# Attention statistics by aggregation and GpSimd's power, and a new order of last steps

### What is the reference?

```python
x = x + attn_a(_layernorm(x))   # qkv = x @ W_qkv + b; scores / scale * band mask of 64; out = scores @ v; layer norm of out * ln_w + ln_b
x = x + ffn(_layernorm(x))      # logits = x @ Wg + bg; top 2 of 8 experts; gelu(x @ W1 + b1) @ W2 + b2, mixed by gates
x = x + attn_b(_layernorm(x))   # 16 heads of linear attention with relu features and decay; out @ W_o.T + b_o
x = x + ffn(_layernorm(x))
```

```python
def _layer_norm(h, w, b):
    mu = jnp.mean(h, axis=-1, keepdims=True)
    var = jnp.var(h, axis=-1, keepdims=True)
    return (h - mu) * jax.lax.rsqrt(var + LN_EPS) * w + b
qkv = x @ W_qkv + b_qkv
q, k, v = jnp.split(qkv, 3, axis=-1)
scores = jnp.einsum('bid,bjd->bij', q, k) / scale
scores = scores * _band_mask(T, ATTN_SPAN, x.dtype)[None, :, :]
out = jnp.einsum('bij,bjd->bid', scores, v)
return _layer_norm(out, ln_w, ln_b)
```

### What was edited?

In attention, `moments` gives way to `bn_aggr` for every tile and one addition of epsilon on VectorE, and one `pow` with -0.5 on GpSimd (`roots`); the statistics of x have two places, so that the normalisation of x of the next group uses those of the step before and stands behind the measuring of the group after. The steps from G on are written out, with masks ahead of statistics, the residual split in two parts and logits stored at other places. In the linear attention the last output product stands ahead of the turning of rows of group 5 on TensorE, and the copy that feeds it ahead of the normalisation on ScalarE. The diff, with its context shortened:

```diff
@@ -277,8 +277,21 @@
...
             zeros = sb("zeros", [P, ROW], c=c)
-            st = sb("a_st", [P, 3 * GT, 6], c=c)
+            st = sb("a_st", [P, 4 * GT, 6], c=c)
             shift = sb("a_shift", [P, GT], c=c)
+            mean_var = sb("a_mean_var", [P, 4 * GT, 2], c=c)
+            var_eps = sb("a_var_eps", [P, 4 * GT], c=c)
+            rsq = sb("a_rsqrt", [P, 4 * GT], c=c)
+            minus_half = sb("a_minus_half", [P, 4 * GT], c=c)
+            def of_x(g):
+                return 3 * GT * (g % 2)
+            def span(g):
+                return (0 if g + 2 < G and g % 2 == 0 else 2 * GT if g == G + 2 else 3 * GT if g == 1 else GT,
+                        GT if g == 0 else 2 * GT if g == 2 else 4 * GT if g + 2 < G and g % 2 else 3 * GT)
 
...
@@ -289,6 +302,7 @@
...
             s_dve = sem("a_dve_steps")
+            s_power, s_var, s_rsq = sem("a_exponent"), sem("a_variances"), sem("a_rsqrts_ready")
             s_rows = sem("a_rows")
...
@@ -418,7 +432,7 @@
...
                         act.activation(rows1[:, g % 2, t, :], x_sb[:, g * GT + t, :], ACT.Identity,
-                                       scale=rs[:, 2 * GT + t:2 * GT + t + 1], bias=shift[:, t:t + 1]).then_inc(s_rows1, 1)
+                                       scale=rsq[:, 2 * GT + t:2 * GT + t + 1], bias=shift[:, t:t + 1]).then_inc(s_rows1, 1)
 
...
@@ -438,27 +452,34 @@
...
                 act.wait_ge(s_b, 16 * 6)
-                for g in range(G + 3):
-                    if g < G:
-                        take_q_k(g)
+                for g in range(G):
+                    take_q_k(g)
                     if g >= 3:
...
                         copy_rows(g + 1)
-                    if g < EXPERTS:
-                        round_weights(g, 0)
-                    if 1 <= g <= G:
+                    round_weights(g, 0)
+                    if g >= 1:
                         take_out(g - 1, 0)
...
                         take_turned(g - 3)
-                    if 1 <= g <= G:
+                    if g >= 1:
                         take_out(g - 1, 2)
                         take_out(g - 1, 3)
-                    if g < EXPERTS:
-                        round_weights(g, 1)
+                    round_weights(g, 1)
+                take_out(G - 1, 0)
+                take_out(G - 1, 1)
+                normalise_1(G - 3)
+                take_out(G - 1, 2)
+                take_out(G - 1, 3)
+                take_turned(G - 3)
+                normalise_1(G - 2)
+                take_turned(G - 2)
+                normalise_1(G - 1)
+                take_turned(G - 1)
 
...
@@ -472,7 +493,7 @@
...
                     for t in range(GT):
-                        steps.did(dve.bn_stats(st[:, t, :], x_sb[:, g * GT + t, :]))
+                        steps.did(dve.bn_stats(st[:, of_x(g) + t, :], x_sb[:, g * GT + t, :]))
 
...
@@ -486,22 +507,25 @@
...
 
-                def moments_of(lo, hi):
+                def variances(lo, hi):
 
                     steps.wait()
-                    moments(dve, steps, hi - lo, of=st, at=lo)
+                    for i in range(lo, hi):
+                        steps.did(dve.bn_aggr(mean_var[:, i, :], st[:, i, :]))
+                    steps.wait()
+                    dve.tensor_scalar(var_eps[:, lo:hi], mean_var[:, lo:hi, 1], LN_EPS, None, ALU.add).then_inc(s_var, 1)
 
...
                     for t in range(GT):
-                        dve.tensor_scalar(rows[:, g % 2, t, :], x_sb[:, g * GT + t, :], mean[:, t:t + 1], rs[:, t:t + 1],
+                        dve.tensor_scalar(rows[:, g % 2, t, :], x_sb[:, g * GT + t, :], mean_var[:, of_x(g) + t, 0:1], rsq[:, of_x(g) + t:of_x(g) + t + 1],
                                           ALU.subtract, ALU.mult).then_inc(s_rows, 1)
...
 
-                    dve.scalar_tensor_tensor(shift[:, :], mean[:, 2 * GT:3 * GT], -1.0, rs[:, 2 * GT:3 * GT],
+                    dve.scalar_tensor_tensor(shift[:, :], mean_var[:, 2 * GT:3 * GT, 0], -1.0, rsq[:, 2 * GT:3 * GT],
                                              ALU.mult, ALU.mult).then_inc(s_sh, 1)
...
@@ -509,19 +533,22 @@
...
                     for t in range(GT):
-                        dve.tensor_scalar(n_sb[:, t, :], o_sb[:, g % 2, t, :], mean[:, GT + t:GT + t + 1], rs[:, GT + t:GT + t + 1],
+                        dve.tensor_scalar(n_sb[:, t, :], o_sb[:, g % 2, t, :], mean_var[:, GT + t, 0:1], rsq[:, GT + t:GT + t + 1],
                                           ALU.subtract, ALU.mult).then_inc(s_n, 1)
 
-                def last_rows(g):
+                def last_out_rows(g):
 
...
                     for t in range(GT):
-                        dve.scalar_tensor_tensor(n_sb[:, t, :], o_sb[:, g % 2, t, :], mean[:, GT + t:GT + t + 1], lw[:, :],
+                        dve.scalar_tensor_tensor(n_sb[:, t, :], o_sb[:, g % 2, t, :], mean_var[:, GT + t, 0:1], lw[:, :],
                                                  ALU.subtract, ALU.mult).then_inc(s_n, 1)
+                def last_residual(g):
                     for t in range(GT):
                         dve.wait_ge(s_n, GT * g + t + 1)
-                        dve.scalar_tensor_tensor(x_sb[:, g * GT + t, :], n_sb[:, t, :], rs[:, GT + t:GT + t + 1], x_sb[:, g * GT + t, :],
+                        dve.scalar_tensor_tensor(x_sb[:, g * GT + t, :], n_sb[:, t, :], rsq[:, GT + t:GT + t + 1], x_sb[:, g * GT + t, :],
                                                  ALU.mult, ALU.add).then_inc(s_res, 1)
...
@@ -561,7 +588,7 @@
...
                     for t in range(GT // 2, GT):
-                        dve.tensor_scalar(rows1[:, g % 2, t, :], x_sb[:, g * GT + t, :], mean[:, 2 * GT + t:2 * GT + t + 1], rs[:, 2 * GT + t:2 * GT + t + 1],
+                        dve.tensor_scalar(rows1[:, g % 2, t, :], x_sb[:, g * GT + t, :], mean_var[:, 2 * GT + t, 0:1], rsq[:, 2 * GT + t:2 * GT + t + 1],
                                           ALU.subtract, ALU.mult).then_inc(s_last_rows, 1)
...
@@ -578,7 +605,8 @@
...
                 measure_x(0)
-                moments_of(0, GT)
+                variances(0, GT)
+                dve.wait_ge(s_rsq, 1)
                 front(0)
...
@@ -586,50 +614,79 @@
...
                 measure_x(1)
-                moments_of(0, GT)
+                variances(3 * GT, 4 * GT)
                 dve.wait_ge(s_cst, 16)
                 dve.wait_ge(s_b, 16 * 6)
-                for g in range(G + 3):
-                    if g + 1 < G:
-                        front(g + 1)
+                for g in range(G):
                     if g + 2 < G:
                         measure_x(g + 2)
-                    if 4 <= g < G + 2:
+                    if g >= 4:
                         keep_logits(g - 4)
-                    if 2 <= g < G + 2:
+                    if g >= 2:
                         measure_out(g - 2)
-                    lo = 0 if g + 2 < G else GT if g < G + 2 else 2 * GT
-                    hi = 3 * GT if g >= 3 else 2 * GT if g >= 2 else GT
                     if g >= 4:
                         dve.wait_ge(s_rows1, GT * (g - 3))
-                    moments_of(lo, hi)
+                    variances(*span(g))
+                    if g + 1 < G:
+                        dve.wait_ge(s_rsq, g + 2)
+                        front(g + 1)
+                    if g >= 2:
+                        dve.wait_ge(s_rsq, g + 3)
+                        out_rows(g - 2)
                     if g >= 3:
                         shift_of_residual()
-                    if g == G + 2:
-                        last_normalise()
-                        keep_logits(g - 4)
-                    if 2 <= g < G + 1:
-                        out_rows(g - 2)
-                    elif g == G + 1:
-                        last_rows(g - 2)
-                    if g < G:
-                        take_v(g)
-                    if 1 <= g <= G:
+                    take_v(g)
+                    if g >= 1:
                         masked(g - 1, 0)
...
                         left(g + 1)
-                    if 1 <= g <= G:
+                    if g >= 1:
                         masked(g - 1, 2)
                         masked(g - 1, 3)
-                    if 2 <= g < G + 2:
+                    if g >= 2:
                         measure_residual(g - 2)
+                keep_logits(G - 4)
+                measure_out(G - 2)
+                masked(G - 1, 0)
+                masked(G - 1, 1)
+                dve.wait_ge(s_rows1, GT * (G - 3))
+                variances(*span(G))
+                masked(G - 1, 2)
+                dve.wait_ge(s_rsq, G + 3)
+                shift_of_residual()
+                last_out_rows(G - 2)
+                masked(G - 1, 3)
+                last_residual(G - 2)
+                measure_residual(G - 2)
+                measure_out(G - 1)
+                dve.wait_ge(s_rows1, GT * (G - 2))
+                variances(*span(G + 1))
+                dve.wait_ge(s_rsq, G + 4)
+                shift_of_residual()
```

(54 more changed lines are left out.)

### Where does the old version spend its time?

The page is one execution under the profiler, slowest core; times in us unless marked ns, Lnnn a source line. Parts: engine busy times, 40 slices in busy tenths (PEclk is TensorE's granted clock), DMA queues, the critical chain, the costliest instruction groups (busy, mean ns, idle before and its releaser), DMA issues. The chain is left out here.

```text
span 988.4 us, 19973 instructions
## 1 busy us (share of the span) xinstructions
PE 853.3 (86%) x5560; PEld 764.8 (77%) x5560; DVE 594.3 (60%) x1557; ACT 438.2 (44%) x875; POOL 514.6 (52%) x352
## 2 busy tenths in 40 slices
PE   4898997637999999999428998999379999999994
PEld 4798997625999999999427777998259999999993
DVE  7787665684555555555236564874945555555552
ACT  2445554233555555555213332344435555555552
POOL 1356755004777777877502331110057877777873
PEclk9899998657999999999859999998589999999997
DMA  9644446582444444444353003333824444444443
GB/s 304 231 163 157 151 156 222 197 303 60 69 76 77 77 78 70 78 77 77 38 149 86 1 1 141 137 121 114 303 61 71 78 77 79 80 79 75 80 67 37
DMA packets 80771, 111.12 MB, mean 112 GB/s; under 512 B 15200, under 2 KB 67040, under 8 KB 80160
## 3 DMA queue, kind: packets, MB, share of 16 engines
q0 software_dynamic: 27264, 37.82, 23.9%
q1 hardware_dynamic: 42528, 69.93, 20.2%
q10 hardware_dynamic: 10880, 2.11, 1.2%
HBM read 62.62 MB, written 47.22 MB: 111 GB/s over the span
## 5 line engine op out<-in xcount | busy, mean ns | idle before, releaser
L1043 POOL DMA_INDIRECT m_xg<-row_table,m_idx x142 | 159.7, 1125 | 142.0 <-issue 74.7
L1151 DVE TENSOR_TENSOR m_ht_lo<-m_ht,m_ht_hi 128x512 fp32r<-128x512 f32 x142 | 98.4, 693 | 147.8 <-ACT m_ht L1101 147.8
L1100 ACT ACTIVATE m_ht_hi<-bank 128x512 fp32r<-128x512 f32 x142 | 85.1, 599 | 207.8 <-PE bank L1202 207.8
L1050 POOL DMA_INDIRECT sum<-m_y_sc,m_idx x71 | 115.6, 1628 | 45.9 <-SPq L1073 24.5
L1050 POOL DMA_INDIRECT out_x<-m_y_sc,m_idx x71 | 114.0, 1606 | 41.1 <-SPq L1073 22.3
L247 PE MATMUL bank<-w_hi,m_xt_hi 128*128 x284 | 102.3, 442 | 1.1 <-ACT m_xt_hi L1087 1.1
L247 PE MATMUL bank<-w_hi,m_ht_hi 128*128 x568 | 102.0, 302 | 1.5 <-ACT m_ht_hi L1100 1.5
L1135 DVE TENSOR_TENSOR m_h<-bank,m_b 128x512 f32<-128x512 f32 x142 | 97.1, 684 | 5.6 <-PE bank L252 5.5
L1145 DVE TENSOR_TENSOR m_y<-bank,m_b 128x256 f32<-128x256 f32 x142 | 60.3, 425 | 58.3 <-PE bank L252 57.4
L252 PE MATMUL bank<-w_hi,m_ht_lo 128*128 x568 | 90.6, 281 | 0.0
L252 PE MATMUL bank<-w_hi,m_xt_lo 128*128 x284 | 90.3, 399 | 0.0
(11 more groups left out here) (207 smaller groups left out, 1642.1 us busy)
## 6 DMA issues: line engine op xcount, KB each, us to landing
a_stage<-in_w SPq DMA_DIRECT2D x16, 512.0 KB, 4.2
w_low<-a_stage SPq DMA_DIRECT2D x16, 512.0 KB, 2.9
m_w_lo<-w_low SPq DMA_DIRECT2D x4, 2048.0 KB, 15.1
w_lo<-w_low SPq DMA_DIRECT2D x2, 2560.0 KB, 9.8
a_x_sb<-in_x SPq DMA_DIRECT2D x8, 512.0 KB, 9.8
sum<-a_x_sb SPq DMA_DIRECT2D x8, 512.0 KB, 2.9
row_table<-a_rows_sb SPq DMA_DIRECT2D x8, 512.0 KB, 3.6
m_b<-in_b SPq DMA_DIRECT2D x2, 2048.0 KB, 7.2
```

The costliest lines, as they stand in the source:

```text
L1043: pool.indirect_dma_start(xg[s % RING][:, :], None, table, bass.IndirectOffsetOnAxis(idx[:, s:s + 1], 0)).then_inc(s_g[s % RING], 16)
L1050: pool.indirect_dma_start(total, bass.IndirectOffsetOnAxis(idx[:, s:s + 1], 0), y_sc[s % RING][:, :], None, compute_op=ALU.add).then_inc(s ...
L1100: act.activation(ht_hi[:, :, :], in_bank, ACT.Gelu).then_inc(f_ghi, 1)
L1151: dve.tensor_tensor(ht_lo[:, :, :], ht[:, :, :], ht_hi[:, :, :].bitcast(F32), ALU.subtract).then_inc(f_glo, 1)
```

### How long did it take before?

| | before |
|---|---|
| median of 3 runs | 989.78 us (989.14 to 989.87) |
| profiled execution | 990.19 us, span 988.4 us |
| TensorE, VectorE, ScalarE, GpSimd busy | 86%, 60%, 44%, 52% |
| mean granted clock of TensorE | 0.923 |
| attention | 0 to 200.0 us |
| 95 to 110 us | TensorE busy 15.00 of 15 us, VectorE 10.11, GpSimd 11.81, clock 1.00 |
| 165 to 175 us | TensorE busy 5.13 of 10 us, VectorE 4.96, clock 0.66 |
| 175 to 188 us | TensorE busy 5.90 of 13 us, VectorE 8.74, clock 0.75 |
| linear attention's last steps | 667 to 692 us |

### Faster or slower?

The kernel now needs 1.5% less time.

The changed kernel took 972.64 us (median of four runs, 972.14 to 975.04) against 989.46 us (988.09 to 989.87) for the kernel before: a ratio of 0.985 with a 95% interval of 0.9818 to 0.9883. Repeated with 13 new runs of the kernel before (median 987.59 us), it took 972.71 us, ratio 0.9868, interval 0.9836 to 0.99. The kernel is faster by about 1.5%: 16.8 us in the first comparison and 14.9 us in the medians of the second.

What follows compares the result with a forecast made beforehand. TensorE was taken to pace attention's body, VectorE's order its start and last three steps. Gains of 8 + 2 + 1.5 less 2 in the linear end made 9.5 us, giving 980.3 us, range 976.5 to 984.5.

Steps and rivals of the forecast that it cites:

- The body: Attention from 20 to 160 us: TensorE sets the pace, shorter statistics mostly off the path; 1.5 us of a 2.8 us wait.
- The last three steps: Attention's end: three shorter serial blocks, some 3.5 us, and masks freed, about 5 us; end 8 us earlier.
- The last normalisation: Attention's end: 9 us earlier, the end only 8 us, because last logits also wait for VectorE to store earlier ones.
- The price of a block: Eight aggregations, epsilon, two hand-overs and power take about 2.4 us; each of three serial blocks gives back 1 to 1.5 us.
- The start: Attention's start: lower half of the second group ready about 2 us sooner, out of a 3.6 us wait.
- GpSimd's power does not starve TensorE: Attention: power comes behind weight remainders, but next group's rows use the previous step's power, so TensorE shouldn't starve.
- The linear end: Linear attention's end: output product gains less than 1 us, but group 5's turn stands behind it; 2 us charged.

### Why was the prediction right on the direction and low on the gain?

The kernel is faster because attention became shorter by 15.7 us (184.4 against 200.0 us; 17.0 us in a second pair of traces, for which both kernels were run again unchanged). Most of it comes from VectorE no longer standing in TensorE's way: 8.4 us in the last three steps, 4.6 us in the steady steps of the body (5.7 in the second pair), 2.6 us at the start. The linear attention gave 2.5 us back. The forecast of 980.3 us, 976.5 to 984.5, counted a gain of 9.5 us; 16.8 us were measured, and 14.9 us between the medians of a repetition.

- **The body, forecast 1.5 us: this is the step that failed.** The prediction held that shorter statistics on VectorE are mostly off the path there, and counted a part of the one wait of 2.8 us that TensorE had for VectorE's masks in the trace at hand. The whole wait went, and more: the step with it was 4.6 us longer (23.53 against 18.91 us), 2.75 us of wait and 1.87 us in the same TensorE work, at a granted clock of 0.50 for some 3 us behind it. In a second trace of the kernel before, the clock stayed at 1.00 and the body still lost 5.7 us against the changed kernel, in three steps, with waits for masks of 2.77, 1.15 and 1.14 us. VectorE had no slack there: it was busy for 18.41 us in a step that takes 18.91 us without a wait. Its four row instructions took 4.87 in place of 1.37 us beside GpSimd's products, and the block of statistics came behind them. The old block in the new order left the step at 20.4 us; the new statistics with the rows in their old place left it at 18.9 but made two later ones 20.5 us, beside a product again (4.81 us). The full gain needs both, and moving the rows behind the measuring was not seen as part of the gain at all.
- **The last three steps, forecast 8 us: right in size, but not as a sum of two independent parts.** From the first scores of the last group to the end of attention the kernel before took 37.3 us, the changed one 28.9 us. The forecast added 3.5 us for three shorter blocks of statistics to about 5 us for masks ahead of them. With the old order of the last steps and the new statistics this end took 36.3 us; with the new order and the old block of small instructions 32.8 us. So statistics alone give 1.0 us, the order alone 4.5 us, and together they give 8.4 us. The main cause is the wait for the last group's masks, 5.2 us before and 0.3 us after, with the matmuls behind it, which ran at a clock of 0.52; TensorE's wait for the rows of group 6 fell from 7.1 to 4.0 us.
- **The last normalisation, forecast 9 us earlier against 8 us for the end: right, but for another reason.** It came 9.8 us earlier after the first scores (20.6 against 30.4 us). The prediction laid the difference to last logits that wait for VectorE to store earlier ones; no such wait shows in the kernel before. In the changed kernel the last rows were ready at 177.1 us and were turned at 178.30, when TensorE had done the logits of group 6.
- **The price of a block, forecast 2.4 us, and a saving of 1 to 1.5 us in each of three: close.** Eight aggregations, epsilon, power and hand-overs took 2.60 us twice, against 3.52 and 3.13 us for the old block, and the third, of four, 1.71 against 3.06 us: 2.8 us in all. In the old order most of it was hidden behind masks, products and logits.
- **The start, forecast 2 us: right in size, in part by luck.** It gained 2.6 us (3.0 in the second pair) by the first q copy of group 3, and the second group's lower half came 1.6 and 1.5 us sooner. But only the first trace of the kernel before has the wait of 3.6 us for it; in the second trace it is 2.1 us, as in the changed kernel. There 1.5 us came before the first projection and 1.4 us in a later step, in which TensorE had waited 1.22 us for masks.
- **GpSimd's power does not starve TensorE: right.** Every steady step of the changed kernel took 18.9 us with no wait for masks, in both traces.
- **The linear end, forecast 2 us lost: right.** The stage took 194.1 us against 191.6, and 191.4 us when its old order was put back alone in the changed kernel. The output product started 0.75 us earlier in the stage (173.30 against 174.05 us from its start), but the turn of group 5 went behind its 3.7 us, and the normalisation and turn of group 6 behind that.
- **Nothing was allowed for the mixtures.** They were taken as constant. The first took 301.1 us in one trace of the kernel before, 295.9 in the other and 296.8 in the changed one. The stages that the change touches account for 13.1 us in the first pair (15.68 - 2.55), which from 989.46 us gives 976.3 us, just outside the range, and for 14.7 us in the second. The rest of the 16.8 us is best laid to the mixtures: with their last value ready 282.5 to 283.4 us from their start in every trace, they took 295.1 to 301.1 us, by how long the ordered sums in memory lasted behind it. Whether that is chance or hangs on the kernel stays open; over 13 runs the kernel before ranged from 983.79 to 993.28 us.

The Trainium skill, page "SBUF — State Buffer", section "Who interferes with whom", says that VectorE and GpSimd share a port pair that one instruction holds to its end, that `tensor_scalar` in a fast mode can ask for it, and that VectorE work with one input from SBUF outside those modes does not. The traces agree: row instructions took 4.87 and 4.81 us beside two products of 4.80 and 4.76 us, and bn_stats took 1.39 us for four beside a product.

### What carries over to other kernels?

When an engine that feeds TensorE runs close to the length of a step, count what it may lose to a collision, and look at more than one trace: here one trace showed the loss in one step and another in three. A wait can cost more than its idle time, as the matmuls behind it can be slower (1.87 us behind 2.75 us in one trace, none in the other). Place the instructions that collide after the neighbour's long one, and those that don't beside it. In a pipeline's last steps, shortening a serial block pays only once the work that TensorE waits for stands ahead of it; and moving a long product forward costs whatever chain was waiting behind the piece it passes.

### What did the runs show of the hardware that was not expected?

- GpSimd's power grows with its width: 1.01 us for 4 elements per partition, 1.65 us for 8, and 2.37 us for 12, as this row of the changed kernel shows:

```profile
65.96 2.37 POOL L689 TENSOR_TENSOR a_rsqrt<-a_var_eps,a_minus_half 128x12 f32<-128x12 f32 x1
```

  The old block of 17 instructions took about the same at any width away from a product (3.06 us at 4 elements, 3.13 at 8, 3.22 at 12), and at 12 the new way was the slower one from its first instruction to the normalised attention output (64.65 to 68.37, 3.72 us, against 72.08 to 75.38, 3.30 us); what it gives there is VectorE's time, which is free for other work from 65.88 on.
- A GpSimd product holds up some of VectorE's instructions and not others. Beside one, four row instructions took up to 4.91 in place of 1.37 us and the first small addition of the old block 2.27 in place of 0.18 us, while four bn_stats took 1.39 us and twelve aggregations 0.90 us.
- The ordered sums in memory at a mixture's end took 5.2 us more in one trace of the kernel before than in the other, with the same work ahead of them. A difference of a few microseconds between two kernels with such a stage is read from the stages, not from the total.
